# Second layer's attention rebuilt: row tiles for the scores, the 50 for later keys added in PSUM by TensorE, 32x32 block turns in place of transposes

## The chip, the cores and the metric

One Trainium2 chip, one core of it. The metric is the device time of one launch in microseconds (us); the kernel before took 4235.03 us (median of 3 runs, 4226.23 to 4239.98).

## The reference, cut to what matters

Two adaLN layers on x of 4 batches x 1024 tokens x 128. The change touches only the second layer's attention:

```
h = layernorm(x) * (1 + ca) + sa
q, k, v = h @ Wq, h @ Wk, h @ Wv                  # 16 heads of 64, for each of 4 batches
scores = q @ k^T / 8 - 50 * (key later than query) # a penalty, no mask: all 1024 keys count
attn = softmax(scores)
x = x + ga * ((attn @ v) @ Wr)                    # ga: gate by batch and column
```

Everything is float32. The first layer (causal attention with relative bias, experts) and the local attention layers with their MLP, which follow, are the same before and after.

## The kernel before, in words

The stages run one after the other; the one changed is `attention(nc, g, 1)` (lines 885 to 1350). It computes 64 jobs in order J = 0 to 63. A job is one pair of heads (32 pairs over the batches) and half of the eight 128-query tiles of a batch (tiles 0, 3, 4, 7 or 1, 2, 5, 6). A job has 8 turns s, each one query tile of one head. Every engine has its own instruction list with one loop body for four jobs (`turns`), and they meet by semaphores. The order within a turn is written out, and the projections of the next pair and other small items are dealt to turns by the class `Plan`.

Turn s of job J on TensorE (`turn` in `@block.tensor`):

- scores of 128 queries x 1024 keys (L1136), 4 matmuls of 512 columns: the 64 head dimensions sit in 128 rows together with their remainders after rounding to fp32r, once with q as it is (`q_stack`) and once with its halves exchanged (`q_turned`). They go to one of two sets of two PSUM banks, so the scores of turn s+1 are made while turn s is still read.
- 8 transposes (L1147) of 128x128 blocks of the previous job's probabilities into two turn banks.
- 2 calls (4 recorded matmuls) of the product of probabilities and v (L1163).
- on some turns one item: a projection (L1090 for q and k, L1094 for v), the transposition of the reciprocal sums (L1108), or the out projection (L1115).

VectorE takes the minimum of the negated scores before the query's own tile (L1210), then adds the 50 to the rest and takes the minimum again (L1225), copies the turned blocks of head 0 from PSUM (L1233), makes the remainders (L1189), the reciprocals (L1237, L1244), the scaling of the product (L1276) and the addition to x (L1260). ScalarE takes the exponential with the row sum (L1326), copies the turned blocks of head 1 (L1315), rounds q and k (L1294), copies v (L1300) and the reciprocal rows (L1340). POOL scales and gates weights (L1053, L1069) and makes `q_turned` (L1061). SP's queue loads for each pair a copy of h (`h_pair`, 512 KB) and the weights.

Three lines around which the change turns (L1136 scores, L1147 transposes, L1225 the 50):

```
L1136  mm = pe.matmul(scores_bank(s)[:, k0:k1], q[:, h, q0:q0 + P], k_stack[n][:, h, k0:k1], ...)
L1147  mm = pe.transpose(turn_bank[h][:, i * P:(i + 1) * P], probs[(J - 1) % 2][:, h, i, s * P:(s + 1) * P], g.ident[:])
L1225  dve.tensor_tensor_reduce(out=sc[:, plain:width], in0=sc[:, plain:width], in1=add, ..., op0=ALU.add, op1=ALU.min, ...)
```

Of the kernel before, what the change touches and what calls it, by code (L numbers as in the profile page):

```python
# [8 lines left out]
F32 = mybir.dt.float32  # L9
# [6 lines left out]
ds = bass.ds  # L16
# [8 lines left out]
PAIRS = BATCH * HEADS // 2  # L25
# [735 lines left out]
class Plan:  # L761

    JOBS = 2 * PAIRS
    TILES_OF = ((0, 3, 4, 7), (1, 2, 5, 6))
    ORDER = (3, 2, 1, 0)

    def __init__(self, layer):
        self.layer = layer
        self.causal = layer == 0
        self.rows = 32 if layer == 0 else 64
        self.group = 2 if layer == 0 else 1
        self.GROUPS = 8 // self.group  # L780
        self.prep = 0 if layer == 0 else 6
        self.total = 0
        self.index = {}
        for n in range(self.prep):
            self.index["prep", 0, n] = self.total
            self.total += 1
        for J in range(self.JOBS + 2):
            for s in range(8):
                for kind, job, n in self.items(J, s):
                    self.index[kind, job, n] = self.total  # L790
                    self.total += 1

    def steps(self, J):
        return self.TILES_OF[J % 2][-1] + 1 if self.causal else 8

    def step(self, J):

        return J // 2 * (self.steps(0) + self.steps(1)) + (J % 2) * self.steps(0)

    def width(self, J, i):  # L800
        return (self.TILES_OF[J % 2][i] + 1) * P if self.causal else SEQ

    def plain(self, J, i):

        tile = self.TILES_OF[J % 2][i]
        return max(0, tile - 1) * P if self.causal else tile * P

    def plains(self, J, u=0):

        if J < 0:  # L810
            return 0
        per = [sum(self.plain(j, self.ORDER[s // 2]) > 0 for s in range(8)) for j in range(2)]
        return J // 2 * sum(per) + (J % 2) * per[0] + sum(self.plain(J, self.ORDER[s // 2]) > 0 for s in range(u))

    def first(self, J, kt):

        return sum(tile < kt for tile in self.TILES_OF[J % 2]) * P if self.causal else 0

    def groups(self, J):

        return -(-self.steps(J) // self.group)

    def kts(self, J, m):

        return range(self.group * m, min(self.group * (m + 1), self.steps(J)))

    def product(self, J, s):

        if s % self.group:
            return None, None  # L830
        if s:
            return J - 1, s // self.group - 1
        return J - 2, self.groups(J - 2) - 1

    def items(self, J, s):

        out = []
        if s == 1 and 0 <= J - 2 < self.JOBS:
            out.append(("y", J - 2, 0))
        if s == 2 and 0 <= J - 1 < self.JOBS:  # L840
            out.append(("r", J - 1, 0))
        if self.prep and s in (3, 5, 7) and J < self.JOBS - 2:
            out.append(("prep", J // 2 + 1, 3 * (J % 2) + (s - 3) // 2))
        return out


def at(it, jj, f):

    if isinstance(it, int):
        return f(4 * it + jj)  # L850
    per = f(4 * 3 + jj) - f(4 * 2 + jj)
    return it * per + (f(4 * 2 + jj) - 2 * per)


def wait(eng, sem, it, jj, f):

    v = at(it, jj, f)
    if not isinstance(v, int) or v > 0:
        eng.wait_ge(sem, v)


def settle(eng, sem):

    eng.sem_inc(sem, 1)


def turns(eng, plan, turn):


    last = plan.JOBS // 4 - 1  # L870
# [1626 lines left out]
```

## Time and profile before

| | |
|---|---|
| median of 3 runs | 4235.03 us |
| the profiled execution | 4225.78 us |
| its span in the trace | 4223.8 us |
| TensorE busy over the span | 88% |
| mean granted clock of TensorE | 0.941 of full speed |

The profiled execution is 2.0 us longer than its span and 9.25 us under the median of the runs. A busy share of TensorE counts matmuls whose ends are modelled. A group such as "x8" in a timeline is so many recorded matmuls in a row; a float32 matmul leaves two records.

### The profile page before, as it was taken

To read this page: it belongs to the slowest core of one execution; us is meant where nothing else is said; L and a number is where in the kernel's file an instruction comes from. 1 tells how busy PE (TensorE), PEld (TensorE's weight loads), DVE (VectorE), ACT (ScalarE), POOL (GpSimd) and SP (SyncE) were. 2 spreads that over 40 slices of the span, in tenths; PEclk is the share of its full clock that TensorE was granted. 3 is DMA by queue.
4 is the path that set the end of the run, shared out by engine and by line. 5 is a ranking of instruction groups with operands and counts; after the bars stand their busy time and mean duration, and the time that the engine had idled before them with its cause. 6 is when DMAs were issued, how large, how long until landed. Compare 5 with 4: busy or idle time off the path is not lost. (4 is left out here: it accounts for less than half of the span.)

```text
span 4223.8 us, 72356 instructions
## 1 busy us (share of the span) xinstructions
PE 3724.4 (88%) x22868; PEld 2437.8 (58%) x22868; DVE 2953.0 (70%) x7572; ACT 2253.0 (53%) x4575; POOL 909.7 (22%) x663
## 2 busy tenths in 40 slices
PE   6799999599969999999999999999858887588877
PEld 3455555388846666666666666666546663366652
DVE  4677776455657777777777777777668885588866
ACT  2355555333346666666666666666446663366643
POOL 0000000000010000000000000000058882388850
PEclk8799999699979999999999999999979999799988
DMA  3100000100000000000000000000000000000000
GB/s 132 51 22 19 22 24 9 36 0 0 0 23 8 16 15 15 15 15 15 7 15 15 15 15 15 15 7 15 1 23 1 1 0 5 23 2 1 0 6 20
DMA packets 44577, 67.57 MB, mean 16 GB/s; under 512 B 8323, under 2 KB 29963, under 8 KB 43724
## 3 DMA queue, kind: packets, MB, share of 16 engines
q1 hardware_dynamic: 44412, 65.54, 4.7%
q8 instruction: 83, 1.36, 0.1%
q14 instruction: 82, 0.67, 0.1%
HBM read 38.20 MB, written 10.53 MB: 12 GB/s over the span
## 5 line engine op out<-in xcount | busy, mean ns | idle before, releaser
L1326 ACT ACTIVATE a_probs<-ps,a_row_min 128x1024 f32<-128x1024 f32 x512 | 571.1, 1115 | 252.1 <-DVE a_row_min L1225 251.9
L1163 PE MATMUL ps<-a_turned,a_v 128*64 128x512 f32 x2048 | 552.1, 617 | 32.2 <-DVE a_out_T L1276 32.2
L1210 DVE TENSOR_REDUCE a_plain_min<-ps 128x1 f32<-128x896 f32 (+6 forms) x448 | 309.4, 691 | 345.8 <-PE ps L1136 330.3
L1315 ACT ACTIVATE a_turned<-ps 128x512 f32<-128x512 f32 x512 | 305.7, 597 | 447.8 <-PE ps L1147 447.0
L1147 PE MATMUL ps<-ident,a_probs 128*128 128x128 f32 x4096 | 530.4, 272 | 2.2 <-ACT a_probs L1326 1.1
L1147 PEld LDWEIGHTS ps<-ident,a_probs 128*128 128x128 f32 x4096 | 477.6, 141 | 76.3 <-DVE a_turned L1233 6.0
L1136 PE MATMUL ps<-a_k_stack,a_q_stack 128*128 128x512 f32 x1024 | 492.3, 481 | 3.5 <-ACT a_probs L1326 3.5
L731 ACT ACTIVATE a_probs_T<-ps 128x512 f32<-128x512 f32 x576 | 312.1, 595 | 251.3 <-PE ps L585 215.4
L1136 PE MATMUL ps<-a_k_stack,a_q_turned 128*128 128x512 f32 x1024 | 404.2, 395 | 0.0
L1225 DVE CUSTOM_DVE_ANT_0 ps<-ps,a_causal_rows,a_plain_min 128x128 f32<-128x128 f32 (+6 forms) x448 | 340.2, 759 | 86.2 <-DVE a_plain_min L1210 86.2
L1233 DVE COPY a_turned<-ps 128x512 f32<-128x512 f32 x512 | 351.5, 687 | 8.4 <-PE ps L1147 8.4
L673 DVE TENSOR_REDUCE a_maxima<-ps 128x1 f32<-128x512 f32 (+3 forms) x512 | 246.5, 503 | 124.2 <-PE ps L557 123.9
L1136 PEld LDWEIGHTS ps<-a_k_stack,a_q_stack 128*128 128x128 f32 x1024 | 194.1, 190 | 215.3 <-issue 187.1
L1061 POOL CAST a_q_turned<-a_q_stack 64x1024 fp32r<-64x1024 f32 x128 | 132.5, 1035 | 561.5 <-DVE a_q_stack L1189 550.8
L1929 ACT ACTIVATE t_probs<-ps,t_row_min 128x192 f32<-128x192 f32 x512 | 208.1, 419 | 72.5 <-DVE t_row_min L2020 68.7
L2020 DVE CUSTOM_DVE_ANT_0 ps<-ps,t_mask 128x192 f32<-128x192 f32 x512 | 167.4, 389 | 104.2 <-PE ps L1821 98.1
L1808 PE MATMUL ps<-t_w_part,t_h_part 128*128 128x512 f32 x612 | 170.3, 425 | 70.2 <-DVE t_h_part L1988 60.7
L1136 PEld LDWEIGHTS ps<-a_k_stack,a_q_turned 128*128 128x128 f32 x1024 | 194.6, 190 | 52.7 <-issue 30.1
L677 DVE CUSTOM_DVE_ANT_0 ps<-ps,near_by_query 128x256 f32<-128x256 f32 (+1 forms) x576 | 208.2, 396 | 20.4 <-PE ps L557 20.4
L557 PE MATMUL ps<-a_k_rows,a_q_rows 24*128 24x512 f32 (+3 forms) x768 | 188.6, 434 | 31.3 <-DVE a_maxima L673 15.5
L1765 POOL TENSOR_TENSOR t_probs<-t_probs,t_inv_sum 128x768 f32<-128x768 f32 x128 | 187.8, 1467 | 117.3 <-DVE t_inv_sum L2027 117.3
L1754 POOL TENSOR_TENSOR t_inv_norm<-t_squared_norm,t_minus_half 128x16 f32<-128x16 f32 x68 | 197.9, 2911 | 1.2 <-DVE t_squared_norm L2013 1.2
(234 smaller groups left out, 7034.1 us busy)
## 6 DMA issues: line engine op xcount, KB each, us to landing
a_h_pair<-hT SPq DMA_DIRECT2D x32, 512.0 KB, 3.1
qk_dram<-pj_part SPq DMA_DIRECT2D x16, 512.0 KB, 3.3
a_q_rows<-qk_dram SPq DMA_DIRECT2D x192, 32.0 KB
a_k_rows<-qk_dram SPq DMA_DIRECT2D x192, 32.0 KB
mirrored<-bias_dram SPq DMA_DIRECT2D x2, 2048.0 KB
a_w_qk<-in_w_qk SPq DMA_DIRECT2D x64, 64.0 KB, 2.5
e_w<-in_w SPq DMA_DIRECT2D x3, 1024.0 KB
x<-in_x_in SPq DMA_DIRECT2D x4, 512.0 KB, 5.8
```

The lines of the kernel that those rows point to most:

```text
L673: last = dve.tensor_reduce(m[:, row, h:h + 1], bank[:, col:col + n], AX, ALU.max)
L677: last = dve.tensor_tensor_reduce(out=bank[:, col:col + n], in0=bank[:, col:col + n], in1=g.near_by_query[:, G % 4 * 4 + h, first:first + ...
L731: act.activation(probs_T[(q + s) % 2][:, h, :], key_bank(slot), ACT.Exp).then_inc(probs_done, 1)
L1136: mm = pe.matmul(scores_bank(s)[:, k0:k1], q[:, h, q0:q0 + P], k_stack[n][:, h, k0:k1], start=(m == 0), stop=(m == len(q_stack[n]) - 1))
L1147: mm = pe.transpose(turn_bank[h][:, i * P:(i + 1) * P], probs[(J - 1) % 2][:, h, i, s * P:(s + 1) * P], g.ident[:])
L1163: mm = pe.matmul(out_bank[row:row + rows, off:], v[job // 2 % 2][:, kt, h, :], turned[h][kt % BUFFERS][:, off:], start=(kt < plan.group), ...
L1210: dve.tensor_reduce(plain_min[:, slot:slot + 1], sc[:, 0:plain], AX, ALU.min)\
L1225: dve.tensor_tensor_reduce(out=sc[:, plain:width], in0=sc[:, plain:width], in1=add, scale=1.0, scalar=floor, op0=ALU.add, op1=ALU.min, acc ...
L1233: dve.tensor_copy(turned[0][s % BUFFERS][:, off:], turn_bank[0][:, off:]).then_inc(turned_out[0], 1)
L1315: act.activation(turned[1][s % BUFFERS][:, off:], turn_bank[1][:, off:], ACT.Copy)\
L1326: act.activation(probs[J % 2][:, h, i, 0:width], scores_bank(s)[:, 0:width], ACT.Exp, bias=row_min[:, slot:slot + 1], scale=-1.0, accum_ou ...
L1929: done = act.activation(probs[s][:, j, P - LWIN:], score_of(j), ACT.Exp, bias=row_min[:, s, j:j + 1], scale=-1.0, accum_out=row_sum[:, s, ...
```

## The change

The stage becomes `attention1(nc, g)`, with all jobs written out in a row and no loop. A job is a pair of heads and half of the sequence (tiles 4(J%2)+w, w = 0 to 3), and each step w does one query tile of both heads.

- Scores: q and k are kept as a rounded part and a remainder, 64 rows for each head, so the two heads lie in the two 64-row tiles of TensorE. Three passes (part x part, part x remainder, remainder x part) of 512 keys twice, for both heads. The result fills all four score banks; there is no second set, and the scores of a step wait for both exponentials of the step before.
- The 50 is added by TensorE in the same accumulation: `own_row` x `later` (2 passes of 512-128w columns per head) for the half that holds the query's own tile, `ones` x `fifty` (512 columns) for the half of later keys, which only jobs with even J have.
- VectorE takes one minimum of 1024 columns per head and step, and turns the 128x1024 probabilities in place in 32x32 blocks (`dve.transpose`), both heads, in the step after. `causal_rows`, the transposes on TensorE, the turn banks and the copies out of them are gone.
- Product: after the block turns, row group a (32 rows) holds a block of 32 keys on its rows for the queries 32a to 32a+31 of each tile. Row tile a of TensorE therefore sums over all 32 key blocks for its own queries, with v spread by DMA to all four row groups (`v_own` to `v_all`, 16 transfers of 128 KB per pair). That is 32 key blocks x 2 heads x 4 row tiles = 256 calls a job, each 32 rows x 64 columns against 128 moving columns (4 tiles x 32 queries) of float32, in steps 2 and 3 of the next job, into four banks. ScalarE takes the four banks out; POOL scales them by the reciprocal sums and adds the projected result to x.
- Projections read `g.hT` directly; the load of `h_pair` is gone.

The diff, cut to its core:

```diff
-PAIRS = BATCH * HEADS // 2
...
-def attention(nc, g, layer):
...
+def attention1(nc, g):
...
+        v_own = sb("v_own", [P, TB, P])
+        v_all = [sb(f"v_all{n}", [P, TB, 4, P]) for n in range(2)]
+        own_row = sb("own_row", [P, 2, P], F32R)
+        later = sb("later", [P, 2, BANK], F32R)
+        ones = sb("ones", [P, P], F32R)
+        fifty = sb("fifty", [P, BANK], F32R)
...
+        score_bank = lambda h, c: g.ps[:, 2 * h + c, :]
+        item_bank = lambda n: g.ps[:, 4 + n, :]
+        plain_half = lambda J: 1 - J % 2
+        tile_of = lambda J, w: 4 * (J % 2) + w
...
+                def spread_values(p):
+                    n = p % 2
+                    sp.wait_ge(v_done, 2 * (p + 1))
+                    if p >= 2:
+                        sp.wait_ge(product_done, 2 * (p - 1))
+                    for a in range(4):
+                        for c in range(4):
+                            sp.dma_start(v_all[n][32 * a:32 * a + 32, :, c, :], v_own[32 * c:32 * c + 32, :, :]).then_inc(v_in[n], 16)
...
             @block.gpsimd
...
+                for J in range(JOBS + 3):
+                    made = preps(J)
+                    if job(J - 1):
+                        pool.wait_ge(inv_done, J)
+                        if J >= 2:
+                            pool.wait_ge(r_mm, J - 1)
+                        pool.tensor_copy(inv_wide[:], inv_sum[:].rearrange("p (i h) -> p i h", h=2).unsqueeze(3)
+                                         .to_broadcast([P, 4, 2, 64])).then_inc(wide_done, 1)
+                    if job(J - 2):
+                        pool.wait_ge(out_taken, J - 1)
+                        pool.wait_ge(r_out, J - 1)
+                        if J >= 4:
+                            pool.wait_ge(y_mm, J - 3)
+                        pool.tensor_tensor(out_T[J % 2][:], out_raw[:], inv_rows[J % 2][:], ALU.mult).then_inc(out_done, 1)
+                    if made:
+                        low(*made)
+                    if job(J - 3):
+                        pool.wait_ge(y_out, J - 2)
+                        tile = (J - 3) // 16 * TB + tile_of(J - 3, 0)
+                        rows = g.x[:, tile:tile + 4, :]
+                        pool.tensor_tensor(rows, rows, y_own[:], ALU.add).then_inc(y_added, 1)
+                    if J % 2 == 0 and 2 <= J // 2 < PAIR_COUNT:
+                        gate_output(J // 2)
+                    if J % 2 == 1 and J // 2 + 2 < PAIR_COUNT:
+                        scale_query(J // 2 + 2)
...
+                def scores(J, w):
+                    n, k = J // 2 % 2, 4 * J + w
+                    if w == 0 and J % 2 == 0:
+                        pe.wait_ge(lo_done, 4 * (J // 2 + 1))
+                    if k:
+                        pe.wait_ge(probs_done, 2 * k)
+                    tile = tile_of(J, w)
+                    plain = plain_half(J)
+                    for c in (plain, 1 - plain):
+                        keys = slice(c * BANK, (c + 1) * BANK)
+                        for m, (of_q, of_k) in enumerate(((0, 0), (0, 1), (1, 0))):
+                            for h, own in enumerate(TOP_LOW):
+                                mm = pe.matmul(score_bank(h, c), q_parts[n][of_q][own, tile * P:(tile + 1) * P],
+                                               k_parts[n][of_k][own, keys], start=(m == 0), stop=(m == 2 and c == 0 and plain == 0),
+                                               tile_position=(64 * h, 0))
+                        if c != plain:
+                            for k in range(2):
+                                for h, own in enumerate(TOP_LOW):
+                                    mm = pe.matmul(score_bank(h, c)[:, w * P:], own_row[own, k], later[own, k, 0:BANK - w * P],
+                                                   start=False, stop=(k == 1), tile_position=(64 * h, 0))
+                        elif c == 1:
+                            for h, own in enumerate(TOP_LOW):
+                                mm = pe.matmul(score_bank(h, c), ones[own, :], fifty[own, :], start=False, stop=True,
+                                               tile_position=(64 * h, 0))
+                    mm.then_inc(scores_done, 1)
...
+                def product(J, blocks):
                     n = J // 2 % 2
+                    for b in blocks:
+                        for h in range(2):
+                            for a in range(4):
+                                rows = slice(32 * a, 32 * a + 32)
+                                mm = pe.matmul(g.ps[64 * h:64 * h + 64, 4 + a, 0:P], v_all[n][rows, b // 4, b % 4, 64 * h:64 * h + 64],
+                                               probs[J % 2][rows, h, :, 32 * b:32 * b + 32], start=(b == 0), stop=(b == BLOCKS - 1),
+                                               tile_position=(32 * a, 64 * h))
+                    if b == BLOCKS - 1:
+                        mm.then_inc(product_done, 1)
+                pe.wait_ge(ready, 4)
+                for half in range(2):
...
+                for J in range(JOBS + 3):
+                    for w in range(4):
+                        if job(J):
+                            scores(J, w)
+                        made = preps(J)
+                        if w == 0:
+                            if job(J - 2):
+                                pe.wait_ge(out_taken, J - 1)
+                            if J == 0:
+                                pe.wait_ge(whole_done, 4)
+                                pe.wait_ge(v_done, 2)
+                            if made:
+                                project(*made, 0)
+                                project(*made, 1)
+                            if job(J - 3):
+                                output(J - 3)
+                            if job(J - 1):
+                                rows_of_inv(J - 1)
+                        if w == 1 and made:
+                            if job(J - 3):
+                                pe.wait_ge(y_out, J - 2)
+                            project(*made, 2)
+                        if w == 2 and job(J - 1):
+                            if made:
+                                pe.wait_ge(whole_done, 4 * made[0] + 2 * made[1] + 2)
+                                pe.wait_ge(v_done, 2 * made[0] + made[1] + 1)
+                            if job(J - 3):
+                                pe.wait_ge(y_out, J - 2)
+                            pe.wait_ge(r_out, J)
+                            pe.wait_ge(turned, 8 * J)
+                            pe.wait_ge(v_in[(J - 1) // 2 % 2], 256 * ((J - 1) // 4 + 1))
+                        if w >= 2 and job(J - 1):
+                            product(J - 1, range(16 * (w - 2), 16 * (w - 1)))
...
             @block.vector
...
+                def minima(J, w, h):
+                    slot = 8 * (J % 2) + 2 * w + h
+                    dve.wait_ge(scores_done, 4 * J + w + 1)
+                    dve.tensor_reduce(row_min[:, slot:slot + 1], g.ps[:, 2 * h:2 * h + 2, :].rearrange("p c n -> p (c n)"), AX, ALU.min)\
+                       .then_inc(min_done, 1)
+                def turn(J, w, h):
+                    dve.wait_ge(probs_done, 2 * (4 * J + w) + h + 1)
+                    own = probs[J % 2][:, h, w, :]
+                    dve.transpose(own, own).then_inc(turned, 1)
+                for J in range(JOBS + 1):
+                    for w in range(4):
+                        if w == 0 and job(J - 1):
+                            dve.wait_ge(probs_done, 8 * J)
+                            if J >= 2:
+                                dve.wait_ge(wide_done, J - 1)
                             dve.reciprocal(inv_sum[:], row_sum[:, (J - 1) % 2]).then_inc(inv_done, 1)
+                        if job(J):
+                            for h in range(2):
+                                minima(J, w, h)
+                        last = (J, w - 1) if w else (J - 1, 3)
+                        if job(last[0]):
+                            for h in range(2):
+                                turn(*last, h)
...
+                def exps(J, w, h):
+                    slot = 8 * (J % 2) + 2 * w + h
+                    if w == 0 and h == 0 and J >= 2:
+                        act.wait_ge(product_done, J - 1)
+                        act.wait_ge(inv_done, J - 1)
+                    act.wait_ge(min_done, 2 * (4 * J + w) + h + 1)
+                    act.activation(probs[J % 2][:, h, w, :], g.ps[:, 2 * h:2 * h + 2, :].rearrange("p c n -> p (c n)"), ACT.Exp,
+                                   bias=row_min[:, slot:slot + 1], scale=-1.0,
+                                   accum_out=row_sum[:, J % 2, 2 * w + h:2 * w + h + 1]).then_inc(probs_done, 1)
...
+                for J in range(JOBS + 3):
+                    made = preps(J)
+                    for w in range(4):
+                        if w == 0:
+                            if job(J - 2):
+                                take_out(J - 2)
+                            if made:
+                                high(*made, 0)
+                            if job(J - 3):
+                                take_output(J - 3)
+                        if w == 1 and made:
+                            full(*made, 0)
+                            full(*made, 1)
+                        if job(J):
+                            exps(J, w, 0)
+                            exps(J, w, 1)
+                        if w == 0:
+                            if made:
+                                high(*made, 1)
+                            if job(J - 1):
+                                take_inv(J - 1)
+                        if w == 1 and made:
+                            values(*made)
...
-            attention(nc, g, 1)
+            attention1(nc, g)
```

## Rows read from the trace of the kernel before

**Rows 1.** The page's busy times (us, share, instructions) and granted clock in 40 slices.

```profile
PE 3724.4 (88%) x22868; PEld 2437.8 (58%) x22868; DVE 2953.0 (70%) x7572; ACT 2253.0 (53%) x4575; POOL 909.7 (22%) x663
...
PEclk8799999699979999999999999999979999799988
```

**Rows 2.** Windows of the stage: span, busy per engine, granted clock, DMA share, GB/s.

```profile
1240.00:2980.00 1740.00, 1707.83 (x9288) 1062.20 (x9288) 1265.46 (x2379) 1077.71 (x1832) 154.02 (x180) 1.00 0.04 14
1500.00:1557.04 57.04, 55.96 (x306) 34.78 (x304) 41.49 (x78) 35.30 (x61) 5.13 (x6) 1.00 0.04 14
```

**Rows 3.** Timeline of TensorE, one turn: start, length of the group (us), count.

```profile
1509.96 0.50 PE L1136 MATMUL ps<-a_k_stack,a_q_stack 128*128 128x512 f32 x1
1510.30 0.40 PE L1136 MATMUL ps<-a_k_stack,a_q_turned 128*128 128x512 f32 x1
1510.54 0.39 PE L1136 MATMUL ps<-a_k_stack,a_q_stack 128*128 128x512 f32 x1
1510.77 0.39 PE L1136 MATMUL ps<-a_k_stack,a_q_turned 128*128 128x512 f32 x1
1510.99 1.03 PE L1147 MATMUL ps<-ident,a_probs 128*128 128x128 f32 x8
1511.96 1.08 PE L1163 MATMUL ps<-a_turned,a_v 128*64 128x512 f32 x4
1512.97 0.70 PE L1090 MATMUL ps<-a_h_pair,a_w_qk 128*128 128x512 f32 x1
```

**Rows 4.** First scores of the stage, and the next stage's first instruction (timelines).

```profile
1207.95 0.77 PE L1136 MATMUL ps<-a_k_stack,a_q_stack 128*128 128x512 f32 x1
...
3042.52 0.10 POOL L2325 MEMSET zA<- 64x4 f32 x1 [93.97 <-POOLq L102]
```

**Rows 5.** Groups by shape, stage only, 1240 to 2980: busy us, mean ns, idle before.

```profile
L1326 ACT ACTIVATE a_probs<-ps,a_row_min 128x1024 f32<-128x1024 f32 x489 | 545.5, 1115 | 238.9 <-DVE a_row_min L1225 238.9
...
L1326 ACT ACTIVATION_READ_ACCUMULATOR a_probs<-ps,a_row_min 128x1 f32 x489 | 94.1, 192 | 0.0
...
L1094 PE MATMUL ps<-a_w_v,a_h_pair 128*128 128x128 f32 x496 | 71.8, 288 | 0.0
...
L1090 PE MATMUL ps<-a_h_pair,a_w_qk 128*128 128x512 f32 x122 | 68.7, 645 | 0.0
...
L1340 ACT ACTIVATE a_inv_rows<-ps 128x512 f32<-128x512 f32 x62 | 36.4, 587 | 0.0
...
L1210 DVE TENSOR_REDUCE a_plain_min<-ps 128x1 f32<-128x896 f32 x62 | 67.7, 1092 | 56.1 <-PE ps L1136 56.1
...
L1210 DVE TENSOR_REDUCE a_plain_min<-ps 128x1 f32<-128x128 f32 x62 | 18.1, 292 | 47.2 <-PE ps L1136 47.2
```

**Rows 6.** Small tiles of TensorE elsewhere, timelines: 64 rows; 64 columns; four row tiles.

```profile
3332.30 0.92 PE L1821 MATMUL ps<-t_k_ring,t_q_T 64*128 64x192 f32 x8
...
3339.17 1.09 PE L1850 MATMUL ps<-t_probs_T,t_v_ring 128*64 128x128 f32 x16
...
592.31 0.45 PE L557 MATMUL ps<-a_k_rows,a_q_rows 24*128 24x384 f32 x2
592.32 0.44 PE L574 MATMUL ps<-a_q_less,a_k_rows 26*128 26x384 f32 x2
```

**Rows 7.** VectorE over 1024 elements in SBUF: least/median/most ns.

```profile
L2008 DVE TENSOR_REDUCE t_squared_norm<-t_squares x68: 1204/1206/1209, 3090.3 to 4070.0; 128x16 f32<-128x1024 f32 x68
```

**Rows 8.** POOL groups by shape, whole span: busy us, mean ns.

```profile
L2161 POOL TENSOR_TENSOR m_normed<-m_centred,m_rstd 128x512 f32<-128x512 f32 x18 | 22.7, 1263 | 224.8 <-DVE m_rstd L2285 188.0 <-PE ps L2185 36.8
```

**Rows 9.** Windows of the last stage's MLP, columns as in group 2.

```profile
4106.00:4208.00 102.00, 80.51 (x170) 30.37 (x168) 63.95 (x63) 43.12 (x54) 10.10 (x8) 0.97 0.00 0
4156.70:4160.10 3.40, 1.23 (x4) 0.30 (x3) 0.92 (x2) 3.00 (x4) 0.00 (x0) 1.00 0.00 0
4160.10:4163.50 3.40, 3.40 (x5) 1.11 (x6) 3.40 (x3) 0.00 (x0) 0.00 (x0) 0.51 0.00 0
```

**Rows 10.** DMA issues: KB each, median us from issue to landing.

```profile
a_h_pair<-hT SPq DMA_DIRECT2D x32, 512.0 KB, 3.1
```

More of the change, by code:

```diff
@@ L758, in _ @@
                             take_out(G - 1, 0)
[L761 to L844, printed above, removed]
@@ L847, in at @@
[L847 to L859, printed above, removed]
 def settle(eng, sem):
     eng.sem_inc(sem, 1)
-def turns(eng, plan, turn):
-    last = plan.JOBS // 4 - 1
-    for jj in range(4):
-        turn(0, jj, jj)
-    with eng.Fori(1, last) as it:
-        for jj in range(4):
-            turn(it, jj, 8 + jj)
-    for jj in range(6):
-        turn(last, jj, 4 * last + jj)
@@ L964, in attention, with job, preps @@
+        def job(J):
+            return 0 <= J < JOBS
+        def preps(J):
+            p = J // 2 + 1
+            return (p, J % 2) if job(J) and p < PAIR_COUNT else None
         with nc.Block() as block:
@@ L1073, in _ @@
[L1073 to L1077 removed]
+                pool.memset(own_row[:].bitcast(F32), 1.0)
+                pool.memset(later[:].bitcast(F32), 50.0).then_inc(ready, 1)
+                pool.wait_ge(ready, 1)
+                for rows in TOP_LOW:
+                    for k in range(2):
+                        pool.affine_select(out=own_row[rows, k], in_=own_row[rows, k].bitcast(F32), compare_op=ALU.is_equal, fill=0.0,
+                                           base=-64 * k, pattern=[[1, P]], channel_multiplier=-1)
+                        last = pool.affine_select(out=later[rows, k], in_=later[rows, k].bitcast(F32), compare_op=ALU.is_gt, fill=0.0,
+                                                  base=-64 * k, pattern=[[1, BANK]], channel_multiplier=-1)
@@ L1279, in _ @@
-                if layer == 0:
-                    dve.memset(out_T[0][:], 0.0)
-                for n in range(min(4, plan.prep)):
-                    split(0, 0, None, ("prep", 0, n))
-                turns(dve, plan, turn)
+                dve.wait_ge(ready, 4)
+                def minima(J, w, h):
[3 more added lines that the diff above has]
+                       .then_inc(min_done, 1)
@@ new lines, in high, with full @@
+                def high(p, half, n):
+                    act.wait_ge(prep_mm, 6 * p + 3 * half + n + 1)
+                    parts = (q_parts, k_parts)[half][p % 2]
+                    act.activation(parts[0][:, n * BANK:(n + 1) * BANK], item_bank(n), ACT.Copy).then_inc(hi_done, 1)
+                def full(p, half, n):
+                    before = 4 * p + 2 * half
+                    if before:
+                        act.wait_ge(lo_done, before - 1 + n)
+                    act.activation(whole[n][:], item_bank(n), ACT.Copy).then_inc(whole_done, 1)
@@ new lines, in _ @@
+                for half in range(2):
+                    for n in range(2):
+                        high(0, half, n)
+                        full(0, half, n)
+                    values(0, half)
+                for J in range(JOBS + 3):
[21 more added lines that the diff above has]
+                            values(*made)
```

495 lines of the change are left out of this document (122 added, 373 removed).

## Prediction, made before the change was run

> **What bounds the kernel now.** The page first: TensorE is the busiest engine (88%), and the row of its clock by slices shows it granted in full through the middle of the span [rows 1]. Then windows of the stage that changes: TensorE is busy 1707.83 of 1740 us, VectorE 1265, ScalarE 1078, all at clock 1.00; a stretch of two jobs (57.04 us) shows the same [rows 2]. Then one turn on the timeline: four score matmuls from 1509.96, eight transposes from 1510.99, the product from 1511.96, the next group at 1512.97, so 3.01 us with no gap [rows 3]. The stage runs from 1207.95 to 3042.52 = 1834.6 us, 28.7 us for each of 64 jobs [rows 4]. TensorE's own work is the bound, and only what shortens a job there can shorten the kernel.
>
> **The change, job by job.** The transposes go: 8 turns x 0.97 = 7.8 us of TensorE a job. What comes is a chain, because the four score banks now have no second set: scores (TensorE), two minima (VectorE), the second exponential (ScalarE), then the next scores. I price one step of four, then add.
>
> *Scores.* A pass of 512 columns follows the last by 0.23 to 0.24 (1510.30, .54, .77 in [rows 3]), taken as 0.231 over several turns. Two heads in two 64-row tiles run side by side: the rows show 8 records of 192 columns in 0.92, half of what one after the other would take, and four row tiles starting within 0.02 us [rows 6]. A step has 6 passes and half a pass of `ones` on average (6.5 x 0.231 = 1.50), `later` with 2 x 320 columns on average (0.31), about 0.11 for the first weights and 0.16 from last start to end: 2.08. If the two heads did not overlap, it would be 3.9.
>
> *Chain behind them.* The minimum of 1024 columns from the two ends in the rows, 1092 at 896 columns and 292 at 128, so 1.04 ns a column: 1.225 each, two in 2.41. The exponential 1.115 and its accumulator read 0.19 beside the next: ready after 1.20 [rows 5]. With some 0.12 for semaphores, 3.73 behind the scores' end. A step with nothing else is 2.08 + 3.73 = 5.81; step 1 is this, for v's projection (8 records of 128 columns [rows 5], 0.9 by the transposes' pace) hides in the 3.73.
>
> *Steps 2 and 3* each hold half of the product: 16 blocks x 2 heads x 4 row tiles, two records each = 256 records, 32 rounds if eight tiles of 32 x 64 run side by side. A float32 pass of 128 columns takes 0.109 with two 64-column tiles beside each other (16 records in 1.09, eight rounds and start and end, [rows 6]; eight transposes step by 0.12, [rows 3]). 32 x 0.109 = 3.5, with 0.25 for weights and change of tiles 3.75: just the 3.73 that the chain gives. Each step 5.9. Taken so although only four tiles at once are seen; the bounds are 3.5 and 7.3 (four at once).
>
> *Step 0* is longer. TensorE has, behind the scores, two projections of 0.96 each (two records of 512 columns, 4 x 0.109 a record by the price of 128 columns below, and 0.09 to start; [rows 5] has 645 ns for one with its start and end), the out projection (0.9), then the reciprocal rows. ScalarE waits for this out projection (`take_output`) ahead of the exponentials: 0.1 + 0.96 + 0.96 + 0.9 + 0.2 = 3.1, `take_output` 0.59 [rows 5], then 1.10 + 1.20: 6.0 instead of 3.73, so 8.1.
>
> Sum 8.1 + 5.8 + 2 x 5.9 = **25.7 us** a job against 28.7.
>
> *What lies beside.* VectorE turns two times 128x1024 per step behind its minima. No row shows this operation; the nearest in SBUF with 1024 elements is 1.206 [rows 7], which I take. Two minima and two turns then need 4.85 of each 5.8; they reach the path at 1.67 a turn. Bounds 0.6 (half) and 2.4 (twice). VectorE has 20 us of work a job, ScalarE 13 (8 x 1.3 plus takings and parts), POOL 6.6 (two multiplications and additions at 1.26 each, [rows 8], and the remainders); all hidden. The causal rows' second operation and 16 copies of turned blocks, 8 per engine, leave these engines and pay nothing: the window shows both idle part of the time [rows 2]. v's spreading is 16 DMAs of 128 KB on SP's queue per pair, 2 MB against 512 KB in 3.1 us from issue to landing before [rows 10]: 4 x 3.1 = 12 us if the small pieces cost nothing more, 25 if twice that, and there are some 25 us between v's last copy and the product. The `h_pair` load saved was hidden. Behind SP's wait for v only the same queue's weights stand, wanted a pair later. All of it I count as nothing; if v came late by x, each pair would be x later.
>
> *The clock.* The stage before never pauses, and its clock never falls [rows 2]. Now TensorE pauses some 2.5 us in step 0 and 2.8 in step 1 of each job. In the MLP, 3.4 us with TensorE busy for 1.23 at clock 1.00 are followed by 3.4 us at 0.51, that is at 1.2 GHz instead of 2.4 [rows 9]. Though such pauses recur there, the 102 us around hold a mean of 0.97. One such fall per job delays TensorE's work by up to 1.7 us; some of it falls in hidden work, so I take 0.7 of it, 1.2. Between no fall (0) and two whole ones (3.4).
>
> So a job is 25.7 + 1.2 = **26.9**, within 25.7 to 29.1. The stage is 64 jobs plus what stands behind the last probabilities: two turns 2.4, a whole product 7.1, taking out 0.6, POOL 1.26, out projection 0.9, take 0.6, POOL 1.26 = 14, less 2 for the first jobs that lack a product: 12. 64 x 26.9 + 12 = 1733.6, which is 101 less than 1834.6. The profiled execution goes from 4225.8 to 4125; the median stood 9.2 over it, so **4134**. All else in the launch is unchanged.
>
> The Trainium skill, page "TensorEngine Tiling (Array Packing)", section Key Properties, says that switching the tiling mode drains TensorE. The transposes to product change (1510.99 + 8 x 0.12 to 1511.96) costs under 0.1 here [rows 3], and a job has fewer changes after than before, so the sum would not move by more than 1.
>
> **Rivals.**
>
> *A, slower: the product is bound by its number of small matmuls.* 512 records a job of 32 x 64 cells, each with its weights. The rows show tiles beginning within 0.02 us of each other, but only by four, and at most 16 records in 1.09, one per 0.068 [rows 6]; the forecast needs one per 0.014. If only four work at once, it is 14 us, 7.3 a half; steps 2 and 3 become 2.1 + 7.3 = 9.4, the job 5.8 + 8.1 + 18.8 = 32.7, the stage 2105 (+270), the time 4505. It decides from 5.2 us a half, where the job reaches 28.5 and the gain is gone. Against it: four row tiles at once cost no more than one in the rows. Chance 0.15.
> Here the Trainium skill, page "TensorE: Matmul & The Clock Gate", section "Wait — 56ns, not 53.3ns?", says that matmuls never start less than about 25 ns apart, however small; as an estimate by that page the product would be 12.8 us, the job 31.5, the time 4429. The starts within 0.02 us of four tiles [rows 6] speak against it for different tiles.
>
> *B, slower: VectorE becomes the bound* because a block turn of 1024 takes twice its row. Then a step is 2.45 + 4.8 = 7.3 on VectorE, the job 29.3 and 0.5 for the reciprocals and starts: 29.8, stage 1919 (+85), time 4320. For it: no row has the operation. Against: it reads and writes the same number of elements as the row [rows 7]. Chance 0.10.
>
> *C: the clock falls at both pauses,* wholly on the path: 29.1 a job, stage 1874 (+40), 4275. For it: both pauses are as long as the one in [rows 9]; against: the mean of 0.97 around it. Chance 0.10.
>
> *D: v's spread or another wait eats the gain,* 28.5 a job, 1836, no change. Chance 0.05.
>
> **How the numbers follow.** Forecast 0.60, with its own range 4055 (25.7 a job) to 4215 (28.2). A 0.15, B 0.10, C 0.10, D 0.05. 4040 to 4350 holds the forecast, B, C and D with little missed, and leaves out A. A measurement of this kernel tells 0.3% (13 us) from no change. Faster is the forecast, 0.60; same is D, 0.05; slower is A, B and C, 0.35.
>
> **What would show it.** In steps 2 and 3 the product as 256 records in about 3.7 us; the wait that ends last before scores is ScalarE's exponential, not TensorE's own order; the mean granted clock in the stage 0.85 to 0.95; VectorE idle before its minima, and the first exponential of a job waiting for `take_output`. A job of 32 us with the product over 6 us a half is A; VectorE without pauses is B; TensorE waiting for DMA ahead of the product is D. A job shorter than 25.7 would say that the chain's prices are too high.

## The result: slower by 5.3%, and where the time went

The changed kernel takes 4460.7 us (median of 4 runs, 4446.3 to 4473.1), the kernel before on the same chip 4237.5; the ratio is 1.0526 (95% interval 1.0477 to 1.0575). I had forecast 4134, faster, with a range to 4350. Both were missed.

The page of the changed kernel, busy times, granted clock by slices and instruction queue (to be held against [rows 1]):

```profile
PE 3494.6 (78%) x51796; PEld 2557.9 (57%) x51796; DVE 2815.4 (63%) x6164; ACT 1983.0 (44%) x4191; POOL 1138.8 (25%) x867
...
PEclk8699898699888888989998988888979998899988
...
q8 instruction: 371, 6.08, 0.6%
```

TensorE is busy for less time than before and no longer the bound; there are 2.3 times as many matmul records. The last line is the queue that brings TensorE's instructions: 371 packets of 16 KB. Before the change it had 83: the stage was a loop, and its trace has no such packet between 1421 and 2923 us.

The stage's ends on the timeline (start, length, engine; as [rows 4]):

```profile
1228.37 0.98 PE L945 MATMUL ps<-a_k_part,a_q_part 64*128 64x512 f32 x6 [1.99 <-POOL a_k_part L896]
...
3289.14 0.10 POOL L2126 MEMSET zA<- 64x4 f32 x1 [0.89 <-POOLq L101]
```

3289.14 - 1228.37 = 2060.8 us against 1834.6: 226 us more. The other 20 us by which the span grew (247.6 in all) lie ahead of the stage, in the first layer's attention, whose code is the same. Windows of that stage, changed kernel first, then the kernel before (span, busy us of each engine, clock, DMA):

```profile
400.00:700.00 300.00, 288.86 (x2179) 170.63 (x2179) 214.84 (x872) 163.93 (x304) 0.00 (x0) 0.87 0.07 20
```

```profile
400.00:700.00 300.00, 286.81 (x2304) 169.66 (x2300) 227.85 (x924) 174.22 (x324) 0.00 (x0) 0.95 0.07 20
```

The granted clock there was lower in this one execution (0.87 against 0.95), and other executions of the same kernel are up to 27 us shorter. All kernels below run the same code there, and in their traces the first scores of the stage come anywhere from 1205 to 1226 us, so I take these 20 us for the spread of a run.

The stage's first scores to its end were forecast at 1733.6 us; the 327 us over it are 316 in the 64 jobs and 11 at the two ends.

One job of the changed kernel on TensorE's timeline, from step 1 to the start of the next job (start, length of the group, records, idle before and its releaser):

```profile
1999.93 1.06 PE L945 MATMUL ps<-a_k_part,a_q_part 64*128 64x512 f32 x6 [2.44 <-ACT a_probs L1081]
...
2003.27 1.53 PE L971 MATMUL ps<-a_w_v,hT 128*128 128x128 f32 x8
...
2007.03 1.29 PE L945 MATMUL ps<-a_k_part,a_q_part 64*128 64x512 f32 x6 [2.24 <-ACT a_probs L1081]
...
2010.38 3.67 PE L996 MATMUL ps<-a_probs,a_v_all 32*64 32x128 f32 x225
...
2015.38 0.69 PE L996 MATMUL ps<-a_probs,a_v_all 32*64 32x128 f32 x31 [1.32 <-issue]
...
2016.00 0.97 PE L945 MATMUL ps<-a_k_part,a_q_part 64*128 64x512 f32 x6
...
2017.99 3.49 PE L996 MATMUL ps<-a_probs,a_v_all 32*64 32x128 f32 x207
...
2022.86 0.99 PE L996 MATMUL ps<-a_probs,a_v_all 32*64 32x128 f32 x49 [1.39 <-issue]
...
2023.79 1.66 PE L945 MATMUL ps<-a_k_part,a_q_part 64*128 64x512 f32 x12
```

Two things are to be seen. First, the product (L996) runs at about the pace I had forecast, 225 records in 3.67 us, and then **stops for 1.3 to 1.4 us with nothing to wait for** ("issue"), in each half. (Where a half happens to have no stop, at full clock, it takes 3.87 us; I had 3.75.)

```profile
2041.86 3.87 PE L996 MATMUL ps<-a_probs,a_v_all 32*64 32x128 f32 x256
```

ScalarE's second exponential was through at 2014.08 and 2021.70; the next scores start only at 2016.00 and 2023.79. Second, the scores of steps 1 and 2 take 3.3 us from 1999.93 to 2003.27 and from 2007.03 to 2010.38, those of step 3 take 2.0. The windows show why, columns as above:

```profile
2003.30:2007.00 3.70, 1.50 (x10) 1.30 (x8) 3.62 (x4) 2.35 (x5) 2.26 (x3) 0.90 0.05 15
2007.00:2010.30 3.30, 3.27 (x18) 2.52 (x18) 1.02 (x1) 0.47 (x1) 0.00 (x0) 0.57 0.23 62
```

After a stretch with TensorE busy for 1.50 of 3.70 us the granted clock is 0.57 of full speed, for the most part the lower level of 1.2 GHz.

From the starts of the scores groups in the trace, as a mean over jobs 8 to 55, steps 0 to 3 take 8.2, 6.5, 8.8 and 8.4 us, 31.8 a job. My sum had 8.1, 5.8, 5.9, 5.9, and 1.2 for the clock. So the excess lies for the most part in steps 2 and 3, which hold the product.

### The profile page after: what moved, and what is told of

Read it like the earlier page. It is cut to its first block and busy times, and to the rows that moved or that the text cites. A ratio compares the mean times of both kernels' runs of the same rounds, so it can differ in the third digit from the quotient of the medians.

```text
span 4471.4 us, 123073 instructions
## 1 busy us (share of the span) xinstructions
PE 3494.6 (78%) x51796; PEld 2557.9 (57%) x51796; DVE 2815.4 (63%) x6164; ACT 1983.0 (44%) x4191; POOL 1138.8 (25%) x867
## 3 DMA queue, kind: packets, MB, share of 16 engines
q8 instruction: 371, 6.08, 0.6%
## 5 line engine op out<-in xcount | busy, mean ns | idle before, releaser
L1050 DVE TENSOR_REDUCE a_row_min<-ps 128x1 f32<-128x1024 f32 x512 | 603.2, 1220 | 865.3 <-PE ps L951 865.3
L945 PE MATMUL ps<-a_k_part,a_q_part 64*128 64x512 f32 x3072 | 560.5, 492 | 326.7 <-ACT a_probs L1081 318.9
L996 PE MATMUL ps<-a_probs,a_v_all 32*64 32x128 f32 x32768 | 582.7, 285 | 196.1 <-issue 194.8
L996 PEld LDWEIGHTS ps<-a_probs,a_v_all 32*64 32x64 f32 x32768 | 515.5, 137 | 248.9 <-issue 239.6
L1056 DVE STREAM_TRANSPOSE a_probs<-a_probs 128x1024 f32<-128x1024 f32 x512 | 604.3, 1218 | 0.0
L945 PEld LDWEIGHTS ps<-a_k_part,a_q_part 64*128 64x128 f32 x3072 | 333.3, 226 | 442.7 <-ACT a_probs L1081 349.1
L584 PE MATMUL ps<-near_by_key,ident_r 128*128 128x256 f32 (+1 forms) x1152 | 202.2, 317 | 0.0
L556 PEld LDWEIGHTS ps<-a_k_rows,a_q_rows 24*128 24x128 f32 x768 | 92.9, 203 | 181.9 <-DVE a_maxima L672 80.5
L1356 PE MATMUL ps<-e_h_part,e_w_part 128*128 x768 | 192.8, 400 | 1.6 <-DVEq L1386 1.6
L584 PEld LDWEIGHTS ps<-near_by_key,ident_r 128*128 128x128 f32 x1152 | 166.4, 212 | 42.8 <-issue 31.8
```

What stands on the lines that cost most here:

```text
L556: mm = pe.matmul(query_bank(slot)[:, col:col + nk * P], q_rows[G % 2][rows, tile * P:(tile + 1) * P], k_rows[G % 3][rows, k0 * P:(k0 + nk) ...
L584: mm = pe.matmul(key_bank(slot)[:, col:col + width], g.ident_r[:], g.near_by_key[part][:, q % 4 * 4 + h, first:first + width], start=False ...
L945: mm = pe.matmul(score_bank(h, c), q_parts[n][of_q][own, tile * P:(tile + 1) * P], k_parts[n][of_k][own, keys], start=(m == 0), stop=(m == ...
L996: mm = pe.matmul(g.ps[64 * h:64 * h + 64, 4 + a, 0:P], v_all[n][rows, b // 4, b % 4, 64 * h:64 * h + 64], probs[J % 2][rows, h, :, 32 * b: ...
L1050: dve.tensor_reduce(row_min[:, slot:slot + 1], g.ps[:, 2 * h:2 * h + 2, :].rearrange("p c n -> p (c n)"), AX, ALU.min)\
L1056: dve.transpose(own, own).then_inc(turned, 1)
```

## Experiments

The runs below were taken in three sets, in which the kernel before took 4253 us (half instructions, fills alone, order alone), 4240 (order with fills, three shares, loop) and 4237 (the last three). The ratios are within a set; differences in us between runs of different sets are good to some 15 us. Times per job are from the traces, over jobs 8 to 55.

**Theory F** says that the product's instructions are not there in time: TensorE has some 1200 instructions a job, matmuls and weight loads, for which 4.7 packets of 16 KB a job are fetched; half a product is 512 of them, and TensorE runs through them faster than they are fetched. In the trace's packet records, a fetch started at 2012.78, took 1.24 us, and the product went on at 2015.38; another started at 2020.48, and the product went on at 2022.86: 2.4 to 2.6 us each.

The changed kernel's own trace already speaks for F. From 1300 to 3200 us the product has 125 stops of over 0.6 us, 1.7 us long on average, 3.5 us a job, in 109 of its 120 halves. Counting TensorE's instructions from one stop to the next gives a whole multiple of 256 every time, and one 16 KB packet was fetched for each 256. A stop is thus always at the edge of a packet, wherever in the half that edge falls. The product went on 2.2 to 3.1 us after the start of the last fetch, 2.4 in the middle. It is not v's spreading that holds the fetches up: ahead of 72 of the 125 stops the fetch had next to no other DMA traffic beside it, and the product went on as late after its start (2.4 us against 2.5).

Two other theories stand against it. **Theory C** says that the lower clock after pauses is the main cost. **Theory R** is rival A of the prediction: many small tiles do not run side by side, or cannot be handed out so fast.

### Half the product's instructions at the same array time

```diff
-                    for b in blocks:
+                    for b in blocks[::2]:
...
-                                mm = pe.matmul(g.ps[64 * h:64 * h + 64, 4 + a, 0:P], v_all[n][rows, b // 4, b % 4, 64 * h:64 * h + 64],
-                                               probs[J % 2][rows, h, :, 32 * b:32 * b + 32], ...
+                                mm = pe.matmul(g.ps[64 * h:64 * h + 64, 4 + a, 0:2 * P], v_all[n][rows, b // 4, b % 4, 64 * h:64 * h + 64],
+                                               probs[J % 2][rows, :, :, 32 * b:32 * b + 32], ...
```

> Leaves out every second key block of the product, and lets each remaining call stream the columns of both heads (256, half of them for nothing): the same time in TensorE's array (7.0 us a job), half the product's instructions (512 records of matmul and weights a job instead of 1024). Theory F, instruction supply: TensorE stops 1.0 to 1.6 us inside each half of the product (idle put down to issue) because its instructions have not arrived; these stops go, the product no longer reaches past the exponentials, about 4 us a job less, 4190 to 4230. Theory R, the array or the tiles are the limit: nothing changes, 4440 to 4480. Theory C, the lower clock after pauses is the main cost: at most 30 us less.

Measured: 4162.9 us (4150.7 to 4179.9), ratio to the kernel before 0.9796 (0.9735 to 0.9857), so 298 us under the changed kernel (309 if each is set against the kernel before of its own set). That is 27 us below the range expected by F, and far from R and C. A job takes 27.3 us by the starts of the scores, its steps 7.9, 6.8, 7.0 and 5.7: steps 2 and 3 are 4.5 us shorter.

### Half the instructions and half the array time

The same with `0:P` and `h` kept as they were.

> Leaves out every second key block of the product and streams 128 columns as before: half the instructions and half the array time. F: within 40 us of the run with wide calls, since the array's time was not what bound. R: clearly below it (a half of the product 1.9 instead of 3.8 us). C: TensorE has longer pauses, so the clock is lower, and the time may even be above that of the wide calls.

Measured: 4165.1 us (4151.3 to 4176.1), ratio 0.9803 (0.9745 to 0.9862), 27.3 us a job: the same as with wide calls. Twice the work in the array makes no difference, half the instructions make 298 us, as F had it. R falls, as far as it speaks of the array. From the groups by shape (busy us, mean ns, idle before) of the run with wide calls, 1300 to 2800, where the changed kernel has its "issue":

```profile
L996 PE MATMUL ps<-a_probs,a_v_all 32*64 32x256 f32 x14080 | 419.8, 385 | 0.0
```

and the changed kernel's, 1300 to 3200:

```profile
L996 PE MATMUL ps<-a_probs,a_v_all 32*64 32x128 f32 x30635 | 544.0, 285 | 177.4 <-issue 176.9
```

### As many instructions executed, fewer fetched

These two do not tell the fetching of instructions from the handing out of instructions. A loop does. The first 4 and the last 4 key blocks of the product stay; in each half 12 blocks become three passes over the same 4.

```diff
+                    if blocks[0] == 0:
+                        calls(range(0, 4))
+                    with pe.Fori(0, 3):
+                        calls(range(4, 8))
+                    if blocks[0]:
+                        mm = calls(range(28, 32))
```

> Changed kernel, but 24 of the 32 key blocks of the product are 2 x 3 passes of a loop over the same 4 blocks (so 20 blocks are left out of the sum and 4 are added several times). TensorE executes as many instructions as before, and the array does as much, but only half of the product's instruction bytes are new. If fetching is the limit: the stops in the product go, 4170 to 4260 with some 0.1 to 0.2 us for each of 6 passes. If the limit is how fast TensorE's sequencer hands out instructions: no gain, 4440 or more. If each jump makes it fetch again: slower than 4460.

Measured: 4233.4 us (4215.0 to 4262.0, 10 runs), ratio 0.9972 (0.9939 to 1.0005): 227 us under the changed kernel, with all its executed instructions, and inside the range expected if fetching is the limit. It fetches 2.75 packets a job instead of 4.7. From its timeline:

```profile
2020.41 4.48 PE L997 MATMUL ps<-a_probs,a_v_all 32*64 32x128 f32 x256
```

256 records in 4.48 us without a stop: 0.6 above the 3.87 of straight code at full clock, 0.2 for each of three passes of the loop. (The other half of this job, whose clock was 0.74, took 5.69.) No stop of over 0.6 us is left in the product in any job. So TensorE can execute the product's instructions at that rate; it is their arrival that fails. F holds, and the remainder of R (the sequencer's rate) falls.

### The clock alone

Four matmuls of 512 float32 columns a job are put into TensorE's pauses, two ahead of `rows_of_inv` in step 0 and two behind v's projection in step 1.

```diff
+                def fill(count):
+                    for _ in range(count):
+                        pe.matmul(item_bank(3), g.ident[:], g.hT[:, 0:BANK], start=True, stop=True)
```

> Adds four matmuls of 512 float32 columns per job (16 instructions, 3.5 us of TensorE) in its two pauses, steps 0 and 1, into a bank that is rewritten afterwards; nothing waits for them but TensorE's own next work. C: the granted clock in the stage rises from 0.89 to 0.97 or more, the scores of steps 1 and 2 take 2.2 instead of 2.7 to 3.2 us: 1 to 2.5 us a job less, 4300 to 4400. F: the stops in the product stay, and so the time does not fall under 4300; if the clock costs nothing, 4450 to 4480.

Measured: 4333.8 us (4328.1 to 4348.5), ratio 1.0187 (1.013 to 1.0244): 127 us less, with more work, in the range given for C and over the 4300 that F allows. Windows 1300 to 2800 of the changed kernel, then of this one:

```profile
1300.00:2800.00 1500.00, 1125.66 (x28404) 892.01 (x28400) 878.49 (x803) 633.57 (x1134) 287.85 (x284) 0.89 0.17 39
```

```profile
1300.00:2800.00 1500.00, 1254.09 (x30612) 924.79 (x30606) 930.82 (x850) 671.30 (x1200) 303.96 (x300) 0.98 0.18 42
```

The clock goes from 0.89 to 0.98, the job from 31.8 to 30.0, the scores of steps 1 and 2 from 2.8 and 3.2 us on average down to 2.1 and 2.0. The clock costs 2.0 us a job by the time of the kernel (127 us over 64 jobs), 1.8 by the trace; the stops in the product stay (3.7 us a job, before 3.5; counted are intervals over 0.6 us between two of its records). F is the larger share.

### The order of step 0

```diff
-                            if job(J - 3):
-                                take_output(J - 3)
...
                         if job(J):
                             exps(J, w, 0)
                             exps(J, w, 1)
                         if w == 0:
+                            if job(J - 3):
+                                take_output(J - 3)
```

> ScalarE takes the out projection's result after the two exponentials of step 0 instead of before. By the chain of my forecast step 0 loses 2.2 us (8.1 to 5.9): 4300 to 4340. If step 0 is held by something else (instructions, clock), under 1 us a job: above 4400.

Measured: 4297.9 us (4283.8 to 4313.8), ratio 1.0111 (1.0048 to 1.0174): 163 us less, just under the expected range. A job takes 29.2 us, 2.7 less. Step 0 itself went from 8.2 to 6.4, so 1.8 less, where my chain gave 2.2; most of the rest came in step 1 (6.5 to 5.8), whose scores now run at full clock behind the shorter pause (the clock is 0.93 in the same window). That ScalarE waited for the out projection in step 0 was as forecast.

With two fills in step 1 on top:

> The order of the run before (take_output behind the exponentials of step 0) and two fill matmuls in step 1 only, since step 0 has no long pause left. Clock and order as separate costs: step 1 and 2 at full clock, 1 to 1.5 us a job under the 28.95 of the order alone, 4210 to 4250. If the clock was only the pause of step 0: no change against 4298.

(By the count used here the order alone has 29.2 a job, not 28.95.) Measured: 4244.0 us (4227.9 to 4255.6, 10 runs), ratio 1.0004 (0.9981 to 1.0027): in the expected range, 54 us under the order alone. A job takes 28.4 us, only 0.7 less than with the order alone, where 1 to 1.5 were expected. With order and clock mended and the stops left, the changed kernel only equals the one before.

### The product in three shares: a version that beats both

```diff
                             full(*made, 0)
                             full(*made, 1)
+                            values(*made)
...
-                        if w == 1 and made:
-                            values(*made)
...
-                            product(J - 1, range(16 * (w - 2), 16 * (w - 1)))
+                            product(J - 1, range(0, 8))        # in step 1, behind v's projection and its copy
+                        if w >= 2 and job(J - 1):
+                            product(J - 1, range(12 * w - 16, 12 * w - 4))
```

with the order of step 0 as above, and the product's waits moved to step 1 with it.

> Order as before, and the product in three shares, 8, 12 and 12 key blocks in steps 1, 2, 3, instead of 16 and 16; v is copied ahead of the exponentials of step 1. All instructions stay. F (instruction supply, a burst of more than what lies ready stops TensorE): a share of 12 blocks is 768 bytes less of a burst in three, and step 1's pause is used for fetching; if the supply is limited by how much lies ready, the stops shrink to under 0.5 us and a job takes 26 to 27, 4110 to 4180. If it is limited by its rate over a whole job (five packets of 16 KB, each 2.4 us from the start of its fetch to its first instruction), the job stays near 28, 4240 to 4300.

(The "768 bytes" in it are a slip: four blocks fewer are 128 instructions, 8 KB.) Measured: 4062.7 us (4046.7 to 4070.1), ratio 0.9572 (0.9521 to 0.9622): **4.3% under the kernel before, 398 us under the changed one**. That is 47 us below the better of the two ranges expected, and not for the reason given there: the stops did not shrink to under 0.5 us. The three shares took 235 us off the order alone, with the same instructions. A job of it on the timeline, steps 1 to 3:

```profile
1999.82 0.72 PE L971 MATMUL ps<-a_w_v,hT 128*128 128x128 f32 x5
2001.27 2.08 PE L996 MATMUL ps<-a_probs,a_v_all 32*64 32x128 f32 x128 [0.73 <-issue]
2003.42 0.97 PE L945 MATMUL ps<-a_k_part,a_q_part 64*128 64x512 f32 x6
...
2005.46 2.71 PE L996 MATMUL ps<-a_probs,a_v_all 32*64 32x128 f32 x170
2008.89 0.66 PE L996 MATMUL ps<-a_probs,a_v_all 32*64 32x128 f32 x22 [0.72 <-issue]
2009.48 0.96 PE L945 MATMUL ps<-a_k_part,a_q_part 64*128 64x512 f32 x6
...
2011.46 3.27 PE L996 MATMUL ps<-a_probs,a_v_all 32*64 32x128 f32 x192
2015.22 1.65 PE L945 MATMUL ps<-a_k_part,a_q_part 64*128 64x512 f32 x12 [0.49 <-ACT a_probs L1082]
```

One share runs through (192 records), one still stops. (The 0.73 us ahead of the share in step 1 is no such stop: ScalarE's copy of v, for which it waits, ends at 2001.17.) Step 1's pause is full, and the clock is 0.98 in 1300 to 2800 without any fill. The stops are 2.4 us a job instead of 3.65 with the order alone. A share of 192 records takes some 3.0 us instead of 3.87, so part of a stop now lies where TensorE would have waited for ScalarE anyway. The mean job is 25.8 us, 3.4 less than with the order alone; steps 2 and 3 went from 8.5 each to 6.5 and 6.6, while step 1 went from 5.8 to 6.4. The scores of step 2 went from 2.9 to 2.2 us, so 0.7 of the 3.4 us is the clock there. How the rest divides between fewer stops and stops that are hidden is not shown.

Other shares, 10, 11 and 11 blocks:

> The kernel with three shares, now 10, 11 and 11 key blocks instead of 8, 12, 12. Theory F (supply, stops of 1.7 us, 2.4 a job left): the shares are more even, stops fall a little, step 1 is full (0.6 to start, 0.9 for v, 2.4 for the share): within 20 us of 4063, either way. If only the largest burst decided, 40 us or more below.

Measured: 4067.2 us (4057.6 to 4074.5), ratio 0.9596 (0.9565 to 0.9628): no different, as F had it. Between 12 and 11 blocks in the largest share nothing is to be gained.

What stays of the two costs in this version was asked with two more.

> Three shares with half the key blocks left out and both heads' columns in each call (same array time, half the product's instructions), as in the first run of this kind. F: the remaining 2.4 us of stops a job go, of which some lay in the pauses: 23.3 to 24.5 us a job, 3930 to 4010. If the stops had already been hidden: 4050 to 4070.

Measured: 3942.0 us (3930.3 to 3953.4), ratio 0.9292 (0.9254 to 0.9331), 23.6 us a job, no stop in the product and inside the expected range. So some 1.9 of the 2.4 us of stops are still on the path, 121 us.

> Three shares (8, 12, 12) with the passes that add the 50 left out (own_row x later and ones x fifty), so that the softmax lacks the penalty. The price of this part of the change on the path: 0.54 us of each scores group by my sum (0.31 and 0.23), four a job: 2.2 us a job, 138 us, 3925. Where the product's stops hold a step rather than the chain of scores, minimum and exponential, this is hidden: 3990 to 4030.

Measured: 3972.2 us (3957.6 to 3978.9), ratio 0.9372 (0.934 to 0.9404): 90 us less, 1.4 a job, between the two outcomes expected. (A job is 24.1 us in the trace, 1.7 less.) My sum has 2.2 for these passes. That the difference is hidden by the stops is my reading; no run shows it.

## Why the prediction was wrong, step by step

- **The bound before** (TensorE, 28.7 us a job): the changed kernel can't contradict it, and I have no run on it.
- **VectorE's prices** were right. The groups of the changed kernel, 1300 to 3200:

```profile
L1056 DVE STREAM_TRANSPOSE a_probs<-a_probs 128x1024 f32<-128x1024 f32 x478 | 564.3, 1219 | 0.0
L1050 DVE TENSOR_REDUCE a_row_min<-ps 128x1 f32<-128x1024 f32 x478 | 563.1, 1220 | 789.7 <-PE ps L951 789.7
```

  The block turn takes 1.219 us, the row of [rows 7] had 1.206; the minimum takes 1.220, the line through [rows 5] gave 1.225. Rival B is out: VectorE stands idle ahead of its minima.
- **Scores**: 2.0 us at full clock (2016.00 to 2017.99 above), forecast 2.08 (3.9 if the two heads did not overlap). The two row tiles do overlap.
- **The chain behind them**: 5.7 us is the shortest step 1 in the trace, forecast 5.8. Its mean is 6.5, and 5.8 in the run with fills, so the chain was right and the rest is the clock.
- **Step 0**: 8.2 us, forecast 8.1, and the cause (the out projection taken ahead of the exponentials) was the one named; moving it took 1.8 off step 0 and 2.7 off the job.
- **The clock**: forecast 1.2 us a job, measured 1.8 to 2.0 by filling the pauses. A rougher way gives 1.6: the run with wide calls has no stops, and its 27.3 stand 1.6 over the 25.7 that my own sum has at full clock. The mechanism was right, the term too small by 0.4 to 0.8 us a job, 26 to 51 us in all. Both pauses of a job are followed by slow scores (2.8 and 3.2 us on average, up to 3.8, against 2.0 to 2.1 with the fills), so rival C's mechanism was nearer: two falls, at about 0.6 of its price.
- **The step that failed is the price of steps 2 and 3.** I wrote that half a product takes 3.75 us and "each step 5.9", with the wait for ScalarE's exponential as the last one. The array's part of this was right: 256 records in 3.87 us where nothing stops them, eight tiles of 32 x 64 side by side. What I left out is that these are 512 instructions in a row in straight code, and that they have to arrive. Steps 2 and 3 took 8.8 and 8.4, and it was the product that ended last: in 1300 to 3200 TensorE waits for ScalarE's exponential 119 times, only twice a job, ahead of the scores of steps 1 and 2. Taking half the instructions away gave 4.5 us a job (31.8 to 27.3), and the job is then within 0.4 of the forecast of 26.9; step 3, at full clock, is 5.7. That one term is some 300 of the 327 us between forecast and result. What is left is of the size of the clock's shortfall.
- **Rival A** gave 4505 and was close, for another reason than the true one. Its place (the product) and its direction were right, its mechanism (only four tiles at once, 14 us) was not: with twice the array work the time is the same (4162.9 and 4165.1). By the threshold I gave for it, 5.2 us a half, the halves with their stop (2010.38 to 2016.00 is 5.6) are over it, which is why the result is slower. The rule beside it in the prediction, some 25 ns from start to start (the Trainium skill, page "TensorE: Matmul & The Clock Gate", section "Wait — 56ns, not 53.3ns?"), does not hold between different tiles here: in the half without a stop the first and the last of the 256 starts lie 3.61 us apart, 14 ns for each.
- **v's spreading** is hidden as forecast. TensorE shows no wait for a DMA ahead of the product, and SP itself, in the spreading, waits for ScalarE's v and TensorE's product for 956 of 1900 us. Rival D is out.

The Trainium skill, page "Runtime: NRT & Kernel Launch", section "Instruction fetch mechanics", says that instructions come in blocks of 16 KB, 256 of them, fetched while the current ones run, and that the cost of crossing from one block to the next is mostly hidden. The trace agrees on the blocks (371 packets, 6.08 MB; every stop a multiple of 256 instructions from the last) and not on the hiding: 3.5 us a job were open here.

I could have seen it. The kernel before shows 83 instruction packets for the launch, because its stage was a loop; writing 64 jobs of some 1200 instructions out in a row means 4.7 packets a job, and the product alone 4 of them in 7.5 us. The packets of the kernel before take about 1 us each in its trace as well. The prediction has no term for them at all.

## What to carry to other kernels

Where many small tiles take the place of a few large matmuls, count the instructions of the longest burst and not only the array's time: here 512 of them, which take 3.9 us when they are there, had stops of 1.7 us on average, and written-out code has to fetch every one of them. Spread such bursts into the engine's pauses; that also keeps its clock up. Together with the new order in step 0 it turned a kernel 5.3% slower into one 4.3% faster. When a chain replaces a saturated engine, price the pauses twice: once as idle time and once as the work at the lower clock behind them (about 2 us a job here).

## What the runs showed of the hardware

- Eight TensorE tiles of 32 rows x 64 columns run side by side, with a matmul and a weight load started for one of them every 14 ns (256 records in 3.87 us, end included).
- TensorE's straight code ran dry at the edges of 16 KB packets, 256 instructions apart, most often after some 150 to 240 such pairs in a row; from the start of the last fetch to the next instruction went 2.2 to 3.1 us, 2.4 in the middle. Why the fetch did not start earlier is not shown.
- A loop's passes are not fetched anew: with three passes over 128 instructions in each half of the product a job took 2.75 packets instead of 4.7, and a pass cost about 0.2 us. In the kernel before, a loop body of some 1340 TensorE instructions ran from 1421 to 2923 us without one packet.
- VectorE's 32 x 32 block turn of 128 x 1024 float32 in place takes 1.22 us, as long as a minimum over the same number of elements.
